# Expert slots counted in half blocks: 24 slots of 256 rows and 11 of 128 in place of 35 of 256

**Profile.** The page is one execution under the profiler, slowest core; times in us unless marked ns, Lnnn a source line. Parts: engine busy times, 40 slices in busy tenths (PEclk is TensorE's granted clock), DMA queues, the critical chain, the costliest instruction groups (busy, mean ns, idle before and its releaser), DMA issues.

```text
span 1195.0 us, 22517 instructions
## 1 busy us (share of the span) xinstructions
PE 975.2 (82%) x6842; PEld 795.6 (67%) x6842; DVE 806.1 (67%) x1892; ACT 598.0 (50%) x1114; POOL 333.7 (28%) x291
## 2 busy tenths in 40 slices
PE   4959508999944589989989852599999999999995
PEld 2545408999931244454555431599999999999995
DVE  2373738999935446565565223598989898989893
ACT  0524207888821034543535410466666666666662
POOL 1004051332321102130525253022424242424233
PEclk9766758999975577987988765699999999999998
DMA  7001057777643745380541024678888888888874
GB/s 219 23 6 68 0 192 227 235 233 234 211 161 128 97 111 86 91 124 36 144 73 51 24 72 169 200 227 240 226 236 228 235 227 233 230 234 229 235 185 71
DMA packets 135918, 186.83 MB, mean 156 GB/s; under 512 B 17089, under 2 KB 99714, under 8 KB 135874
## 3 DMA queue, kind: packets, MB, share of 16 engines
q1 hardware_dynamic: 116242, 155.46, 45.7%
q0 software_dynamic: 16128, 26.03, 9.5%
q10 hardware_dynamic: 3504, 4.80, 1.2%
HBM read 143.18 MB, written 42.71 MB: 156 GB/s over the span
## 4 chain that ended last, share of the span: by engine, by line
PE 61%; DVE 12%; issue 9%; DMA 8%; ACT 4%; POOL 3%; SPq 2%; DVEq 1%; POOLq 0%; ACTq 0%
PE bank L854 17%; PE bank L867 17%; PE oacc L686 4%; PE sT L675 3%; DMA token_y<-ysb,desti 3%; PE spair L656 2%; PE spare L703 2%; PE spare L753 2%; DVE wup L1463 2%; PE bank L610 2%; DMA qst<-qk_rows 1%; PE bank L840 1%; PE spair L660 1%; PE spare L711 1%; PE spare L720 1%
## 5 line engine op out<-in xcount | busy, mean ns | idle before, releaser
L854 PE MATMUL bank<-xT,wup 128*128 128x256 f32 x2232 | 282.8, 286 | 7.5 <-DVE xT L1474 7.5
L854 PEld LDWEIGHTS bank<-xT,wup 128*128 128x128 f32 x2232 | 277.1, 195 | 8.8 <-DVE xT L1474 4.0
L867 PE MATMUL bank<-wdn,hid 128*128 128x256 f32 x2232 | 280.9, 285 | 0.5 <-issue 0.5
L867 PEld LDWEIGHTS bank<-wdn,hid 128*128 128x128 f32 x2232 | 270.8, 191 | 0.7 <-issue 0.7
L1154 POOL DMA_INDIRECT out<-ysb,desti x70 | 140.8, 2011 | 302.3 <-ACT ysb L996 263.7
L981 ACT ACTIVATE hraw<-bank,bup 128x256 f32<-128x256 f32 x280 | 117.3, 475 | 114.9 <-PE bank L854 114.9
L1578 DVE TENSOR_REDUCE nm<-spair 128x2 f32<-128x1024 f32 (+3 forms) x128 | 100.8, 819 | 69.8 <-PE spair L660 69.3
L1481 DVE TENSOR_TENSOR hid<-hraw,hid 128x512 fp32r<-128x512 f32 x186 | 128.8, 692 | 6.4
L1041 ACT ACTIVATE pT<-sT 128x384 f32<-128x384 f32 (+1 forms) x192 | 91.8, 524 | 65.3 <-PE sT L675 64.6
L956 ACT ACTIVATE wup<-wraw_up 128x1024 fp32r<-128x1024 f32 (+1 forms) x116 | 96.4, 883 | 52.3 <-DMA wraw_up<-in_up 52.3
L1469 DVE TENSOR_TENSOR wdn<-wraw_down,wdn 128x1024 fp32r<-128x1024 f32 (+1 forms) x116 | 114.9, 1007 | 3.2 <-ACT wdn L963 2.4
(11 more groups left out here) (197 smaller groups left out, 1146.2 us busy)
## 6 DMA issues: line engine op xcount, KB each, us to landing
wraw_up<-in_up SPq DMA_DIRECT2D x35, 1024.0 KB, 5.0
wraw_down<-in_L_ffn_Wdown SPq DMA_DIRECT2D x35, 1024.0 KB, 5.9
xsc<-sorted_x SPq DMA_DIRECT2D x58, 264.0 KB, 2.9
wraw_up<-in_up SPq DMA_DIRECT2D x23, 512.0 KB, 4.2
wraw_down<-in_dn SPq DMA_DIRECT2D x23, 512.0 KB, 4.6
kst<-qk_rows SPq DMA_DIRECT2D x48, 128.0 KB, 5.0
qst<-qk_rows SPq DMA_DIRECT2D x48, 128.0 KB, 8.3
bdn<-in_L_ffn_bdown SPq DMA_DIRECT2D x35, 128.0 KB, 5.1
```

Of the source, the lines that this page charges most:

```text
L854: last = pe.matmul(bank[1 + ch][:, m * BT:(m + 1) * BT], wup[par][:, w, c * L["H"] + h * P:c * L["H"] + (h + 1) * P], xT[par][:, v, c * BT ...
L867: last = pe.matmul(bank[5 + par][:, t * D:(t + 1) * D], hid[par][:, v, h * BT + t * P:h * BT + (t + 1) * P], wdn[par][:, w, h * D:(h + 1) ...
```

**Starting point.**

| | before |
|---|---|
| time, median of 3 runs | 1194.9 us (1192.94 to 1198.2) |
| time of the profiled execution | 1196.79 us |
| span of the profile | 1195.0 us, 22517 instructions |
| busy over the span | PE 82%, DVE 67%, ACT 50%, POOL 28% |
| window 860 to 1180 us (layer 1 experts): busy us of 320 | PE 320.00, DVE 284.43, ACT 216.44, POOL 110.01 |
| the same window: granted clock, DMA share, GB/s | 1.00, 0.80, 222 |
| window 290 to 340 us (layer 0 experts): busy us of 50 | PE 47.45 (383 matmuls), DVE 43.17, ACT 37.51, POOL 18.63 |
| the same window: granted clock, DMA share, GB/s | 1.00, 0.56, 179 |
| weight loads of layer 1, 1024 KB each, issue to landing | up 5.0 us, down 5.9 us |
| row scatter of layer 1 on POOL, chain of waits 731 to 745 us | 0.96 us each, the transfer of the last 5.93 us |

**Task.**

```python
# layer 0: 8 experts, 2 per token, hidden 512
scores = sigmoid(xf @ gate_w.T); _, sel = top_k(scores + expert_bias, 2)
w_t = sum(where(sel == e, top_scores, 0))          # weight of expert e for a token
acc += square(relu((xf * w_t) @ w_up[e].T)) @ w_down[e].T
# layer 1: 12 experts, 3 per token, hidden 1024
topw, sel = top_k(x @ Wg, 3); topw = softmax(topw)
y[e] = gelu(x @ Wup[e] + bup[e]) @ Wdown[e] + bdown[e]
out = sum_e cw[e] * y[e]
```

**Patch.** The counts are taken in half blocks of 128 rows. An expert's rows become pairs of halves (slots of 256 rows) and at most one odd half (a slot of 128 rows). All pair slots stand first, then the odd ones: 16 and 7 in layer 0, 24 and 11 in layer 1. The loops run over the pair slots alone; the half slots are unrolled behind them. In a half slot, PE streams 128 columns through each up weight tile and runs down for one row tile, ACT and DVE work on half as many hidden and row columns, and POOL scatters one tile. The weights are loaded and split as in a full slot. The slot table takes more DVE operations. The diff is cut; ACT and DVE narrow their tiles in the way that PE does.

```diff
@@ -28,13 +28,13 @@
 E0, K0, H0 = 8, 2, 512
 E1, K1, H1 = 12, 3, 1024
 
-NB0 = B * S * K0 // BT + E0 - 1
-NB1 = B * S * K1 // BT + E1 - 1
-assert NB0 % 2 and NB1 % 2
-
-
...
         SPLITS = {2: [[(0, 0), (0, 1)], [(1, 0), (1, 1)]],
                   4: [[], [(0, 0), (0, 1)], [(1, 0)], [(1, 1)]]}
 
+        def tiles_of(i, j):
+
+            return 1 if isinstance(j, int) and j >= LAYERS[i]["PB"] else BT // P
+
         def raw(i, which, par):
...
@@ -406,7 +414,8 @@
                     if not isinstance(j, int) or j >= 2:
                         hold(M["xt_psum"], j + (-1))
                     row = sp.value_load(starti[0:1, bass.ds(j, 1)], min_val=0, max_val=L["E"] * ROOM)
-                    sp.dma_start(xsc[par][:, :, :], sorted_x[bass.ds(row, BT), :].rearrange("(i p) d -> p i d", p=P)).then_inc(M[("x_even", "x_odd")[par]], 16)
+                    n = tiles_of(i, j)
+                    sp.dma_start(xsc[par][:, 0:n, :], sorted_x[bass.ds(row, n * P), :].rearrange("(i p) d -> p i d", p=P)).then_inc(M[("x_even", "x_odd")[par]], 16)
 
                 def load_up(j, par):
                     first = isinstance(j, int)
@@ -461,9 +470,11 @@
                     load_down(s + 2, par)
                     load_bias(s + 1, 1 - par)
 
-                with sp.Fori(0, (NB - 3) // 2) as t:
+                with sp.Fori(0, (L["PB"] - 4) // 2) as t:
                     step(2 * t, 0)
                     step(2 * t + 1, 1)
+                for s in range(L["PB"] - 4, NB - 3):
+                    step(s, s % 2)
                 step(NB - 3, 0, last=True)
...
@@ -835,15 +846,17 @@
                 def turn(j, par):
 
                     pe.wait_ge(M["x_set"], j + 1)
+                    n = tiles_of(i, j)
                     for c in range(KC):
-                        for t in range(2):
-                            last = pe.transpose(bank[0][:, c * BT + t * P:c * BT + (t + 1) * P],
+                        for t in range(n):
+                            last = pe.transpose(bank[0][:, (c * n + t) * P:(c * n + t + 1) * P],
                                                 xsc[par][:, t, c * P:(c + 1) * P], ident)
                     last.then_inc(M["xt_psum"], 1)
 
                 def up(j, par):
                     pe.wait_ge(M["xT_ready"], j + 1)
                     pe.wait_ge(M["up_ready"], 2 * j + 2)
+                    W = tiles_of(i, j) * P
                     for ch in range(CH):
 
                         pe.wait_ge(M["h_raw"], j * CH + (ch + 1))
@@ -851,9 +864,9 @@
                             h = 2 * ch + m
                             for c in range(KC):
                                 for w, v in PARTS:
-                                    last = pe.matmul(bank[1 + ch][:, m * BT:(m + 1) * BT],
+                                    last = pe.matmul(bank[1 + ch][:, m * W:(m + 1) * W],
                                                      wup[par][:, w, c * L["H"] + h * P:c * L["H"] + (h + 1) * P],
-                                                     xT[par][:, v, c * BT:(c + 1) * BT],
+                                                     xT[par][:, v, c * W:(c + 1) * W],
                                                      start=(c == 0 and w + v == 0), stop=(c == KC - 1 and w == 1))
                         last.then_inc(M["up_psum"], 1)
 
@@ -861,11 +874,12 @@
                     pe.wait_ge(M["down_ready"], 2 * j + 2)
                     pe.wait_ge(M["h_ready"], j * CH + (CH + 2))
                     pe.wait_ge(taken, j + 1)
-                    for t in range(2):
+                    n = tiles_of(i, j)
+                    for t in range(n):
                         for h in range(HT):
                             for v, w in PARTS:
                                 last = pe.matmul(bank[5 + par][:, t * D:(t + 1) * D],
-                                                 hid[par][:, v, h * BT + t * P:h * BT + (t + 1) * P],
+                                                 hid[par][:, v, (h * n + t) * P:(h * n + t + 1) * P],
...
@@ -873,16 +887,17 @@
                 turn(0, 0)
                 up(0, 0)
                 turn(1, 1)
-                with pe.Fori(0, (NB - 3) // 2) as t:
+                with pe.Fori(0, (L["PB"] - 2) // 2) as t:
                     up(2 * t + 1, 1)
                     turn(2 * t + 2, 0)
                     down(2 * t, 0)
                     up(2 * t + 2, 0)
                     turn(2 * t + 3, 1)
                     down(2 * t + 1, 1)
-                up(NB - 2, 1)
-                turn(NB - 1, 0)
-                down(NB - 3, 0)
+                for j in range(L["PB"] - 2, NB - 2):
+                    up(j + 1, 1 - j % 2)
+                    turn(j + 2, j % 2)
+                    down(j, j % 2)
                 up(NB - 1, 0)
                 down(NB - 2, 1)
...
@@ -1142,26 +1161,28 @@
                 M = moe[i]
                 pool.sem_inc(M["y_out"], 2)
 
-                def store(t, par):
+                NB, PB = LAYERS[i]["NB"], LAYERS[i]["PB"]
+
+                def store(t, par, n=BT // P):
                     pool.wait_ge(M["y_ready"], 2 * t + (par + 3))
                     pool.sem_inc(pool_turn, 1)
                     pool.wait_ge(M["dest_ready"], 2 * t + (par + 1))
                     pool.sem_inc(pool_turn, 1)
-                    for r in range(2):
+                    for r in range(n):
                         to = bass.IndirectOffsetOnAxis(desti[par][:, r:r + 1].bitcast(U32), 0)
                         ys = ysb[par][:, r * D:(r + 1) * D]
                         if i == 1:
                             pool.indirect_dma_start(out, to, ys, None, compute_op=ALU.add).then_inc(M["y_stored"], 16)
                         else:
                             pool.indirect_dma_start(token_y, to, ys, None).then_inc(M["y_stored"], 16)
-                    pool.wait_ge(M["y_stored"], 64 * t + 32 * (par + 1))
+                    pool.wait_ge(M["y_stored"], 64 * t + 32 * (par + 1) if n > 1 else 16 * PB + 16 * (2 * t + par + 1))
                     pool.sem_inc(M["y_out"], 1)
 
-                NB = LAYERS[i]["NB"]
-                with pool.Fori(0, NB // 2) as t:
+                with pool.Fori(0, PB // 2) as t:
                     store(t, 0)
                     store(t, 1)
-                store(NB // 2, 0)
+                for j in range(PB, NB):
+                    store(j // 2, j % 2, 1)
 
             def attention1():
...
@@ -1341,41 +1362,57 @@
             def blocks(i):
 
                 L, R = LAYERS[i], route[i]
-                E, K, NB = L["E"], L["K"], L["NB"]
+                E, NB = L["E"], L["NB"]
                 dve.tensor_copy(placei[:, 0:E], place[0:1, 0:E]).then_inc(R["place_ready"], 1)
 
-                chn.link(dve.tensor_tensor(nblk[:, 0:E], place[:, 0:E], con[:, C_PLACE:C_PLACE + E], ALU.subtract))
-                chn.link(dve.tensor_scalar(nblk[:, 0:E], nblk[:, 0:E], 1.0 / BT, None, ALU.mult))
-                n = B * S // BT
-                chn.link(dve.tensor_tensor(reach[:, 0:E, :], nblk[:, 0:E].unsqueeze(2).broadcast_to((P, E, n)),
-                                           con[:, C_IB:C_IB + n].unsqueeze(1).broadcast_to((P, E, n)), ALU.is_gt))
-                chn.link(dve.tensor_reduce(nblk[:, 0:E], reach[:, 0:E, :], AX.X, ALU.add))
-                chn.link(dve.tensor_copy(upto[0][:, 8:8 + E], nblk[:, 0:E]))
-
+                ct, hv = count[:, 0:E], halves[:, 0:E]
+                n = B * S // P
+                pairs, odd = upto[0][:, 0, 8:8 + E], upto[0][:, 1, 8:8 + E]
+                chn.link(dve.tensor_tensor(ct, place[:, 0:E], con[:, C_PLACE:C_PLACE + E], ALU.subtract))
+                chn.link(dve.scalar_tensor_tensor(reach[:, 0:E, :], con[:, C_IB:C_IB + n].unsqueeze(1).broadcast_to((P, E, n)), float(P),
+                                                  ct.unsqueeze(2).broadcast_to((P, E, n)), ALU.mult, ALU.is_lt))
+                chn.link(dve.tensor_reduce(hv, reach[:, 0:E, :], AX.X, ALU.add))
+                chn.link(dve.scalar_tensor_tensor(reach[:, 0:E, 0:n // 2], hv.unsqueeze(2).broadcast_to((P, E, n // 2)), 0.5,
+                                                  con[:, C_IE:C_IE + n // 2].unsqueeze(1).broadcast_to((P, E, n // 2)), ALU.mult, ALU.is_ge))
+                chn.link(dve.tensor_reduce(pairs, reach[:, 0:E, 0:n // 2], AX.X, ALU.add))
+                chn.link(dve.scalar_tensor_tensor(odd, pairs, -2.0, hv, ALU.mult, ALU.add))
+
+                two = shift[:, 0:E]
+                chn.link(dve.tensor_scalar(two, pairs, -2.0, None, ALU.mult))
+                chn.link(dve.tensor_copy(shift[:, 2 * E - 1:2 * E], two[:, E - 1:E]))
+                chn.link(dve.tensor_tensor(shift[:, E:2 * E - 1], two[:, 0:E - 1], two[:, 1:E], ALU.subtract))
+                chn.link(dve.tensor_scalar(moved[:, 0:1], pairs[:, 0:1], 2.0, None, ALU.mult))
                 for n, d in enumerate((1, 2, 4, 8)):
                     old, new = upto[n % 2], upto[1 - n % 2]
```

(120 more changed lines are left out.)

2 lines of the change are left out of this document (1 added, 1 removed).

**Forecast.** TensorE was taken to pace layer 1's slots at 11.95 us, with DVE and weight transfers close behind. Gains of 19, 9 and 3 us less 2 us for the table made 29 us, hence 1166 us, range 1148 to 1188.

**Outcome.** Faster: a run takes 2.7% less time than it did.

| | before | after |
|---|---|---|
| time, median | 1195.57 us (1192.94 to 1198.2, 4 runs) | 1162.3 us (1159.51 to 1167.16, 4 runs) |
| ratio | | 0.9726, 95% interval 0.9686 to 0.9766 |
| span of the profile | 1195.0 us | 1165.4 us |

The kernel became 2.7% faster. The profiled spans differ by 29.6 us, and the start times of a few landmarks in the two traces say where (all in us). A turn is the group of transposes with which PE begins a slot's rows; the gather is the transfer that reads `token_y`, layer 0's result, once its last scatter has landed.

What follows compares the result with a forecast made beforehand.

Steps and rivals of the forecast that it cites:

- Layer 1's half slots: Layer 1's expert loop: 11 slots of half width each save 1.7 us, a gain of 19 us.
- Layer 0: Layer 0's expert loop: DVE's work falls to about 5.3 us from a 6.8 us slot; 7 slots gain some 9 us.
- What a narrow product costs: Narrow float32r products on PE cost by their columns, so a half slot's up falls to 4 to 5 us, down to 2.9.
- What holds the half slot: Layer 1's half slots: the raw down buffer's landing, splits and issue bound the slot at 10.3 us, PE needing about 8.
- The transfers' rate: Layer 1's half slots, half of down's bytes: bytes over rate set the slot; PE then sets 8.5 us; 1147 to 1151 us.
- The last down and store: The last down and store are halved, which gives about 3 us.
- The table: Longer slot table: about 4 us more DVE in each layer, mostly hidden behind the row scatter, 2 us on the path.
- The way to a slower kernel: Whole kernel: it becomes slower, chance 0.09.

**Why the prediction was right, and where its steps missed.**

**The main cause.** The change made the kernel 2.7% faster (1195.57 to 1162.3 us) because the work of 18 slots was halved. A slot is one block of token rows with one expert's two matrices, up and down. In layer 1 TensorE (PE) set the pace of the slots at 11.95 us. In a half slot it runs 24 down products fewer, and the slots came to stand 9.96 us apart on average. With those 24 products put back alone, TensorE was busy without a gap at 11.30 us a slot and the kernel took 1174.5 us, 1.7% under before instead of 2.7%. With everything of the change kept but the slots left at 256 rows, the kernel took as long as before (ratio 0.9996, 0.9968 to 1.0023). The rest of the gain, 12.8 us in layer 0, is read from the traces; no run took layer 0's narrowing apart.

**The size.** 29 us were forecast; the medians moved by 33 and the profiles by 29.6. Several terms were off and offset each other, so that the sum came so close was partly luck. Layer 1's half slots were to give 19 us, and from its first turn to its last the gain was 15.5. (A turn is the group of transposes with which TensorE begins a slot's rows.) The forecast counted 11 slots at 1.7 us. In the trace two intervals still hold a full down and save 0.65 us each, eight save 2.0 on average, together 17.2 us, and the stretch from the first turn to the third, 1.7 us longer than before, takes some of it back. Layer 0 was to give 9 us and gave 12.8 up to the gather that reads its results.

**What a narrow product costs: this step missed.** The prediction read from four attention products of mixed width that float32r products cost by their columns, and put the half slot's up at 4 to 5 us. It takes 5.3 us: 112 ns a product at 128 columns against 120 at 256. The rows it leaned on could not tell the two laws apart: four products in 0.38 us are 95 ns each, whether columns set that or a floor per product. The turns of the same expert slots before were a better hint, in the chain of waits:

```profile
955.77 0.44 PE bank L840 x4
```

These are four transposes of 128 columns each, 110 ns apiece. The step cost little, as TensorE did not hold the half slot in the end, but it hid which half of the change pays: leaving out down's products saves 2.9 us of TensorE a slot, narrowing up's columns about 0.4 us. No run here changed the weight loads of the products alone, so why a narrow one costs 112 ns and not half of 120 is not shown.

**What holds the half slot: right, with a round behind it overlooked.** Layer 1 has one raw buffer for each weight matrix, into which the transfer goes before ACT makes a high part of the weights and DVE a low part. The prediction named the cycle of the one raw buffer for down (landing, high part, two low parts, next issue) and put it at 10.3 us; the trace has 9.7 to 9.9 us, as the landing took 5.4 to 5.5 us there and not 5.9. It did not see the round that stands right behind. With a second raw buffer for down the chain of waits goes over two slots: the scatter of results lands (6.3 us), DVE sets the next destinations and splits up's low parts, up's one buffer is loaded (5.6 us), ACT splits and weighs, and the next scatter but one is issued. Such a round takes 19.5 to 20.1 us. Those slots stood 9.7 to 9.8 us apart. With down's bytes halved instead, the last slots stood 9.6 to 9.8 us apart; with up's halved too, 8.4 to 9.0 at the full clock, and TensorE's own work is 8.4 to 8.5. The transfers' rate was the rival, and it fell: at 212 GB/s, with 256 seen in the changed kernel, the slots did not close up.

**Layer 0: right in kind, too small.** Its slots took 6.6 to 7.0 us before, and the last four half slots take 5.1 to 5.4, as the forecast of about 5.3 us of DVE work had it: from 303.48 to 319.25 us DVE is busy for 15.07 of 15.77 us, 5.0 a slot. The turns end 7.1 us earlier. On top of that comes layer 0's own end: from the last turn to the gather took 20.7 us before and 14.7 after, as three short slots and one scatter for each slot instead of two stand in it. The prediction's only term for an end was about 3 us for the last down and store, without a layer.

**The last down and store.** About 3 us were forecast. Layer 0's end gave 6.0 us and layer 1's 0.8. In layer 1 the last down waited 5.9 us for its weights and then ran at a lower clock, 4.63 us for 24 products against 3.0 at the full one.

**The table: mostly hidden, as forecast.** 4 us more of DVE in each layer were forecast and 2 us on the path. In layer 1 the table's operations take 10.8 us where they took 5.8, and they end more than 13 us before the first turn, so they are hidden. From layer 0's gather to layer 1's first turn the kernel is 0.6 us shorter. But from the first turn to the third every profile with the new table has 22.4 to 23.3 us, the one of the kernel before 21.2, as the second up waits longer and runs at a lower clock. What in the new code causes that is open.

**The way to a slower kernel: the clock fell once.** The prediction gave a slower kernel a chance of 0.09. The clock fell among the half slots after one gap (busy for 4.40 of 6 us, then a granted clock of 0.60 over 11 us), and the two slots there took 12.32 and 10.50 us where their neighbours at the full clock took 8.4 to 10.3. That is some 3 us more than two slots of 9.8. In the last 30 us of half slots the clock stayed at 1.00 although TensorE was busy for only 26.6 us. Ahead of the fall TensorE waited 0.6 us (before the turn at 1059.35 us) and 1.0 us (before up at 1063.63 us), on a late chain that began with the scatter's landing. But two waits of 0.4 and 1.0 us (before the turn at 1120.10 us and up at 1124.38 us) were followed by up at the full clock (1.00 from 1124 to 1139 us). No run here changed the waits alone, so what makes the clock fall is not shown.

**What to carry to other kernels.**

When slots are made narrower, count products before columns: here a 128-column float32r product cost 112 ns and a 256-column one 120, so nearly all of what TensorE saved came from the products that vanished. Then ask what cycle stands behind the engine that is relieved, and whether there is more than one. Here freeing the raw down buffer alone took the half slot from about 9.8 us only to 9.6 to 9.8, as a round over two slots, through up's transfer and the scatter of results, is nearly as long; shortening both transfers took it to between 8.4 and 9.0. And a buffer more is not free: with a second raw buffer for down the scatter's median landing went from 5.7 to 7.3 us, in a round that had been hidden by an estimated half microsecond, and the full slots from 11.95 to 13.2 us and more.

**What was not expected of the hardware.**

A second raw buffer for down, meant to help, made the full slots slower, from 11.95 to 13.2 us and more. The median landing of the result scatter went from 5.7 to 7.3 us and that of down's weights from 5.8 to 8.5 us, while the rate of the full slots fell from 228 GB/s (860 to 1035 us) to 199 (800 to 1090 us). The kernel ended 0.75% slower than before the change. That the scatter's landing is in the cycle that holds the slot is shown by the chain of waits; that it takes longer because both weight transfers now run beside it is only argued, and no run here separates the two.
